# Quantised attention: bytes and head stacks turned by DMA instead of TensorE, and the score banks regrouped

## The edit

Both kinds of transposes become DMA transposes on the SyncE queue: the bytes as 16-bit words straight from `qa_r` to `qa_words`, and each head's query and key stacks (now four blocks of 32 wide, the fourth zero) to `qa_qa` and `qa_ka`. The repeat of the queries moves from VectorE to GpSimd. Bank 6 joins the scores: 1,024 keys of a tile go to one of two pairs of banks ("wide"), the other 1,024 to two of the three single banks 4, 5 and 6, one scored early and one late. For one tile in three the two single banks are not adjacent, and their exponential is two instructions. The inverse sums are turned per half head into the rows of bank 7 that the values leave free, and the outputs are normalised per half head. The loads of `ff_a` and `ff_b` move to ScalarE's queue. Some semaphores of the layer norms are merged.

```diff
+            turn_q(0)
+            turn_k(0)
+            for n in range(QT):
+                h, t = divmod(n, TT)
+                sp.wait_ge(qa_exp_wide, n + 1)
+                if n >= 3:
+                    sp.wait_ge(qa_rt_made, n - 2)
+                sp.dma_start_transpose(qa_words[:, n % 3, :, :], qa_r[:, n % 3, :].bitcast(U16)
+                                       ).then_inc(qa_words_in[n % 3], 16)
+                if t == 1 and h + 1 < HEADS:
+                    turn_q(h + 1)
+                    turn_k(h + 1)
...
+            def turn_k(h):
+
+                sp.wait_ge(qa_kt_made, h + 1)
+                if h >= 2:
+                    sp.wait_ge(qa_wide, TT * (h - 1))
+                    sp.wait_ge(qa_late, TT * (h - 1))
+                sp.dma_start_transpose(qa_ka[:, h % 2, :, :], qa_kt[:, h % 2, :, :, :].rearrange("p t a b -> p (t a b)")
+                                       ).then_inc(qa_ka_in[h % 2], 16)
...
+        def qa_wide_banks(n):
+
+            return n % 2 * 2
+
+        def qa_single_banks(n):
+
+            return 4 + 2 * n % 3, 4 + (2 * n + 1) % 3
...
-            for n in range(QT + LAG + 2):
+            qa_scores_early(0)
+            qa_scores_wide(0)
+            for n in range(QT + LAG + 3):
                 if n < QT:
-                    qa_scores(2 * n + 1)
-                if n <= QT and qa_extra(n):
-                    qa_turn(qa_extra(n))
+                    qa_scores_late(n)
                 if n + 1 < QT:
-                    qa_scores(2 * n + 2)
-                if 1 <= n <= QT:
-                    qa_turn(("r", n - 1))
+                    qa_scores_early(n + 1)
                 if LAG <= n < QT + LAG:
                     qa_values((n - LAG) // 2, (n - LAG) % 2)
+                if n + 1 < QT:
+                    qa_scores_wide(n + 1)
+                if n >= 8 and n % 4 == 0:
+                    qa_turn_z(n // 4 - 2)
...
-            qa_maximum(0)
-            for n in range(QT + 1):
+            qa_max_early(0)
+            qa_max_wide(0)
+            for n in range(QT + 2):
                 if n < QT:
-                    qa_maximum(2 * n + 1)
+                    qa_max_late(n)
                     qa_bias(n)
                 if n + 1 < QT:
-                    qa_maximum(2 * n + 2)
...
-                if n >= 1:
-                    qa_take_words(n - 1)
...
+            for n in range(QT):
+                if n >= 9 and n % 4 == 1:
+                    qa_take_out(n // 4 - 2)
                 act.wait_ge(qa_nb_made, n + 1)
...
+                if n >= 3:
+                    act.wait_ge(qa_words_in[n % 3], 16 * (n // 3))
+                qa_exp_singles(n)
+                wide = qa_wide_banks(n)
+                qa_exponent(n, psum[:, wide:wide + 2, :].rearrange("p a b -> p (a b)"), 0, 1).then_inc(qa_exp_wide, 1)
...
             def spread_words(n):
 
-                pool.wait_ge(qa_taken, qa_no["r", n])
                 p = n // 2
+                pool.wait_ge(qa_words_in[n % 3], 16 * (n // 3 + 1))
                 if n % 2 == 0 and p >= 3:
                     pool.wait_ge(qa_pv, 2 * (p - 2))
```

More of the change, by code:

```diff
@@ L19 @@
 U8 = mybir.dt.uint8
-U32 = mybir.dt.uint32
+U16 = mybir.dt.uint16
 ALU = mybir.AluOpType
@@ L87, in decoder_program @@
         y_added = [sem(f"y_added{i}") if i not in (4,) else None for i in range(SUB)]
-        var_made = [sem(f"var_made{i}") for i in range(SUB)]
-        std_made = [sem(f"std_made{i}") for i in range(SUB)]
+        var_made, std_made = sem("var_made"), sem("std_made")
         x_normed = [sem(f"x_normed{i}") for i in range(SUB)]
@@ L121, in act_std @@
             for half in range(2):
-                act.wait_ge(var_made[i], half + 1)
+                act.wait_ge(var_made, 2 * i + half + 1)
                 nc.scalar.activation(std[:, half * TB:(half + 1) * TB],
                                      meanvar[:, half * TB:(half + 1) * TB, 1], ACT.Sqrt,
-                                     bias=eps_ln[:, :]).then_inc(std_made[i], 1)
+                                     bias=eps_ln[:, :]).then_inc(std_made, 1)
         sa_wq = at("sa_wq", WA, [P, FT, D])
@@ L204, in decoder_program @@
         qa_sm = at("qa_sm", WA + 35.625, [P, 2, HEADS])
[L205 to L213, removed]
+        qa_nsq = at("qa_nsq", WA + 36, [P, TT, HEADS])
+        qa_mx = at("qa_mx", WA + 36.5, [P, 2, TT, 3])
+        qa_m = at("qa_m", WA + 36.75, [P, 2, TT])
+        qa_nb = at("qa_nb", WA + 37, [P, 2, TT])
+        qa_zp = at("qa_zp", WA + 38, [P, 3, TT, 3])
+        qa_z = at("qa_z", WA + 37.5, [P, 2, TB])
+        qa_rz = at("qa_rz", WA + 37.75, [P, 2, TB])
         qa_q, qa_q_out = sem("qa_q"), sem("qa_q_out")
@@ L241, in decoder_program @@
[L241 to L246, removed]
+        qa_ints, qa_kt_made, qa_qrep_made = sem("qa_ints"), sem("qa_kt_made"), sem("qa_qrep_made")
+        qa_qa_in = [sem(f"qa_qa_in{j}") for j in range(2)]
+        qa_ka_in = [sem(f"qa_ka_in{j}") for j in range(2)]
+        qa_words_in = [sem(f"qa_words_in{j}") for j in range(3)]
@@ new lines, in decoder_program @@
+        qa_wide, qa_early, qa_late = sem("qa_wide"), sem("qa_early"), sem("qa_late")
+        qa_max, qa_nb_made, qa_zp_zero = sem("qa_max"), sem("qa_nb_made"), sem("qa_zp_zero")
+        qa_exp_narrow, qa_exp_wide = sem("qa_exp_narrow"), sem("qa_exp_wide")
+        qa_rt_made, qa_pv, qa_oz = sem("qa_rt_made"), sem("qa_pv"), sem("qa_oz")
+        qa_rz_made, qa_rzrep_made, qa_zt, qa_of_made = (sem(f"qa_{x}") for x in ("rz_made", "rzrep_made", "zt", "of_made"))
+        LAG = 5
+        QC = HEADS * HALF
@@ L250, in decoder_program, with qa_chunk, qa_out_rows @@
+        def qa_wide_banks(n):
+            return n % 2 * 2
+        def qa_single_banks(n):
+            return 4 + 2 * n % 3, 4 + (2 * n + 1) % 3
+        def qa_chunk(n, late):
+            early_bank, late_bank = qa_single_banks(n)
+            return 2 + int((early_bank < late_bank) == late)
+        def qa_out_rows(hc):
+            o, z = 2 * hc % 4 * HD, (2 * hc + 1) % 4 * HD
+            return slice(o, o + HD), slice(z, z + HD)
         ff_a = at("ff_a", WB + 8, [P, FT, ARROWS * RANK])
@@ L586, in _ @@
             pe.wait_ge(qa_v_made, KT)
[L588 to L620, removed]
@@ L622, in qa_scores, with qa_score @@
-            def qa_scores(u):
-                n, c = u // 2, u % 2
-                h, t = divmod(n, TT)
[L626 to L629, removed]
+            def qa_score(n, b, k):
+                h, t = divmod(n, TT)
+                return mm(bank(b), qa_qa[0:3 * HD, h % 2, t, :],
+                          qa_ka[0:3 * HD, h % 2, k * 4:k * 4 + 4, :].rearrange("p a b -> p (a b)"),
+                          start=True, stop=True)
@@ new lines, in qa_scores_early, with qa_scores_late @@
+            def qa_scores_early(n):
+                h, t = divmod(n, TT)
+                if t == 0:
+                    pe.wait_ge(qa_qa_in[h % 2], 16 * (h // 2 + 1))
+                    pe.wait_ge(qa_ka_in[h % 2], 16 * (h // 2 + 1))
+                if n >= 2:
+                    pe.wait_ge(qa_exp_narrow, n - 1)
+                qa_score(n, qa_single_banks(n)[0], qa_chunk(n, False)).then_inc(qa_early, 1)
+            def qa_scores_late(n):
+                if n >= 1:
+                    pe.wait_ge(qa_exp_narrow, n)
+                qa_score(n, qa_single_banks(n)[1], qa_chunk(n, True)).then_inc(qa_late, 1)
@@ L630, in qa_scores, with qa_scores_wide @@
+            def qa_scores_wide(n):
+                if n >= 2:
+                    pe.wait_ge(qa_exp_wide, n - 1)
                 for j in range(2):
[L631 to L634, removed]
+                    ins = qa_score(n, qa_wide_banks(n) + j, j)
+                ins.then_inc(qa_wide, 1)
@@ L636, in qa_values @@
             def qa_values(p, part):
                 hc, j = p // 2, p % 2
-                h, o = hc // 2, hc % 4 * HD
-                if j == 0 and part == 0 and hc >= 4:
-                    pe.wait_ge(qa_oz, hc - 3)
+                h, o = hc // 2, qa_out_rows(hc)[0]
+                if j == 0 and part == 0 and hc >= 2:
+                    pe.wait_ge(qa_oz, hc - 1)
                 if part == 0:
@@ L644, in qa_values, with qa_turn_z @@
                 for k in range(part * 8, part * 8 + 8):
-                    ins = mm(bank(7)[o:o + HD, j * 2 * P:(j + 1) * 2 * P], qa_v[:, k, h * HD:(h + 1) * HD],
+                    ins = mm(bank(7)[o, j * 2 * P:(j + 1) * 2 * P], qa_v[:, k, h * HD:(h + 1) * HD],
                              qa_rt[:, p % 3, k, :], start=(k == 0), stop=(k == KT - 1))
                 ins.then_inc(qa_pv, 1)
-            for use in qa_uses[:3]:
-                qa_turn(use)
-            qa_scores(0)
-            for n in range(QT + LAG + 2):
+            def qa_turn_z(hc):
+                if hc >= 2:
+                    pe.wait_ge(qa_of_made, hc - 1)
+                pe.wait_ge(qa_rzrep_made, hc + 1)
+                for t in range(TB):
```

(187 more changed lines are left out.)

70 lines of the change are left out of this document (21 added, 49 removed).

## What the kernel has to compute

```python
q = _fq_sym(q * scale, axis=-1)      # integers of -127..127 times a scale, per token and head
k = _fq_sym(k, axis=-1)
v = _fq_sym(v, axis=2)               # one scale per channel
attn = jnp.einsum('bhqd,bhkd->bhqk', q, k)
attn = jax.nn.softmax(attn, axis=-1)
attn = _fq_unsigned(attn, axis=-1)   # s = max / 255, round(attn / s), 0..255
out = jnp.einsum('bhqk,bhkd->bhqd', attn, v)
return out @ Wp + bp
```

## Where the time went without the edit

| | |
|---|---|
| time, median of 3 | 2351.18 us (2350.97 to 2356.08) |
| the profiled execution's own time | 2351.71 us, span 2349.9 us |
| busy, share of the span | PE 84%, VectorE 56%, ScalarE 39%, GpSimd 17% |
| TensorE, bytes turned (L599) | 512 transposes, 110.4 us busy |
| VectorE, words copied out (L1042) | 128 copies, 87.7 us busy |

### Profiler output for the unedited kernel

How to read it: one execution, slowest core, us unless ns; L and a number is a source line. 1 busy time by engine, 2 the same in 40 slices (tenths; PEclk the granted TensorE clock), 3 DMA queues, 4 the chain that set the end, 5 groups by cost and what they waited for, 6 DMA issues and landing times.

```text
span 2349.9 us, 21748 instructions
## 1 busy us (share of the span) xinstructions
PE 1977.2 (84%) x7536; PEld 997.8 (42%) x7536; DVE 1310.7 (56%) x2574; ACT 919.0 (39%) x1681; POOL 389.7 (17%) x248
## 2 busy tenths in 40 slices
PE   8999989956666666666688998799998999979998
PEld 3466544333333333333344443333333333325885
DVE  1477564966666666666756537345454255532555
ACT  0277401155545554554522113144341344433552
POOL 1000010054444444444321001000000000003000
PEclk9999989968787877787899999799999999998999
DMA  7133200100000000000002010111210011400000
GB/s 256 41 80 70 99 0 0 48 25 1 1 0 1 1 0 1 0 1 1 0 1 100 0 59 5 40 31 41 72 35 21 10 33 39 142 22 21 1 1 36
DMA packets 23996, 78.39 MB, mean 33 GB/s; under 512 B 7504, under 2 KB 7632, under 8 KB 21072
## 3 DMA queue, kind: packets, MB, share of 16 engines
q1 hardware_dynamic: 23888, 77.01, 11.0%
HBM read 43.43 MB, written 2.10 MB: 19 GB/s over the span
## 4 chain that ended last, share of the span: by engine, by line
PE 65%; DVE 21%; ACT 9%; issue 3%; DMA 1%; SPq 1%; POOL 0%; POOLq 0%; DVEq 0%; ACTq 0%
PE psum L483 30%; PE psum L774 10%; DVE qa_mx L1025 7%; ACT qa_r L1393 6%; PE psum L645 4%; PE psum L766 4%; PE psum L632 4%; PE psum L540 3%; PE psum L748 3%; PE psum L599 2%; DVE qa_m L1032 2%; PE psum L520 2%; PE psum L529 1%; ACT qa_ka L1386 1%; DVE qa_rzrep L1052 1%
## 5 line engine op out<-in xcount | busy, mean ns | idle before, releaser
L1393 ACT ACTIVATE qa_r<-psum,qa_nb,qa_sq 128x1024 uint8<-128x1024 f32 x256 | 307.0, 1202 | 339.9 <-DVE qa_nb L1034 339.9
L1025 DVE TENSOR_REDUCE qa_mx<-psum 128x1 f32<-128x1024 f32 x256 | 312.0, 1219 | 122.5 <-PE psum L632 122.0
L1600 POOL CAST qa_rt<-qa_words 128x2048 bf16<-128x2048 uint8 x128 | 242.4, 1894 | 400.6 <-DVE qa_words L1042 294.3
L1195 DVE TENSOR_REDUCE ca_mx<-psum 128x1 f32<-128x512 f32 x256 | 173.1, 690 | 199.6 <-PE psum L748 199.6
L774 PE MATMUL psum<-ca_e,ca_v 128*64 128x512 f32 x512 | 260.8, 611 | 0.0
L599 PE MATMUL psum<-ident,qa_r 128*128 128x128 f32 x512 | 110.4, 355 | 174.9 <-ACT qa_ka L1386 113.1
L632 PE MATMUL psum<-qa_ka,qa_qa 96*128 96x512 bf16 x512 | 180.7, 460 | 83.1 <-ACT qa_r L1393 76.0
L1519 ACT ACTIVATE ca_e<-psum 128x512 f32<-128x512 f32 x256 | 149.4, 597 | 229.3 <-PE psum L766 227.9
L599 PEld LDWEIGHTS psum<-ident,qa_r 128*128 128x128 f32 x512 | 83.1, 185 | 224.9 <-ACT qa_ka L1386 128.7
L645 PE MATMUL psum<-qa_rt,qa_v 128*32 128x256 bf16 x1024 | 178.1, 334 | 0.0
L1042 DVE TENSOR_SCALAR qa_words<-psum 128x512 uint32<-128x512 uint32 x128 | 87.7, 685 | 109.8 <-PE psum L599 109.8
(11 more groups left out here) (246 smaller groups left out, 3143.1 us busy)
## 6 DMA issues: line engine op xcount, KB each, us to landing
ca_ks<-ca_kp SPq DMA_DIRECT2D x96, 128.0 KB, 2.3
ca_qs<-ca_qp SPq DMA_DIRECT2D x96, 64.0 KB, 2.0
sa_qs<-sa_high SPq DMA_DIRECT2D x32, 128.0 KB, 2.3
sa_ks<-sa_high SPq DMA_DIRECT2D x32, 128.0 KB, 2.3
qa_ctx<-in_ctx SPq DMA_DIRECT2D x1, 4096.0 KB, 13.2
ca_ctx<-in_ctx SPq DMA_DIRECT2D x2, 2048.0 KB, 10.4
me_w<-in_me_w SPq DMA_DIRECT2D x2, 2048.0 KB, 9.2
x_feat<-in_x_feat SPq DMA_DIRECT2D x2, 1024.0 KB, 8.5
```

Of the source, the lines that this page charges most:

```text
L1025: v.tensor_reduce(qa_mx[:, h % 2, t, c:c + 1], qa_pair(u), AX_X, ALU.max).then_inc(qa_max, 1)
L1195: v.tensor_reduce(ca_mx[:, i // 2, i % 2:i % 2 + 1], bank(n % 2), AX_X, ALU.max).then_inc(ca_max, 1)
L1393: s.activation(qa_r[:, n % 3, c * 1024:(c + 1) * 1024], qa_pair(u), ACT.Exp, bias=qa_nb[:, h % 2, t:t + 1], scale=qa_sq[:, t, h:h + 1], ac ...
L1600: g.tensor_copy(qa_rt[:, p % 3, :, n % 2 * P:(n % 2 + 1) * P].rearrange("p (b j) q -> p b j q", b=4), qa_words[:, n % 3, :].bitcast(U8).re ...
```

## Measured

Run time went down by 9.7%.

| | before | after |
|---|---|---|
| time, median | 2353.38 us (2350.97 to 2356.08, 4 runs) | 2123.81 us (2121.24 to 2128.16, 4 runs) |
| ratio, 95% interval | | 0.9026 [0.9006, 0.9046] |
| first to last exponential | 483.3 to 1195.2 us | 494.9 to 971.0 us |
| per tile (span of the above / 128) | 5.56 us | 3.72 us |

The change saves 230 us. The profiled executions give the same: spans of 2349.9 and 2121.8 us.

What follows compares the result with a forecast made beforehand. The prediction took a chain across engines, with no engine full, to bound the stage at 5.56 us a tile. 2351 - 225 gained + 10 for the later start = 2136, rounded to 2140 us, range 2070 to 2300.

Steps and rivals of the forecast that it cites:

- 5.56 us a tile before, set by a chain across engines and not by a full engine: Rewritten stage, 483.3 to 1195.2 us: 128 tiles at 5.56 us; no engine fills that, a chain across engines sets it.
- the ScalarE copy of 1 us between the exponentials: Stage before: stack transposes share bank 6 with the bytes and insert a ScalarE copy of about 1 us between exponentials.
- 3.8 us a tile after, 225 us gained: Changed stage: 3.8 us expected for each of 128 tiles, 1.76 us less per tile, 225 us gained.
- The loop of two tiles: Changed stage: wide scores through maxima, bias, narrow exponential and values to wide scores two tiles on, about 7.2 us.
- The engine loads: Changed stage, per tile: VectorE 3.35 us, ScalarE about 3.0, GpSimd 2.9, TensorE towards 3.6 at the low clock.
- The start of the stage 10 us later: Before the stage: memsets and query repeat on GpSimd, then two DMA transposes, return about 10 us of the gain.
- The open price: SyncE queue, ten transposes a head, one double: 256 KB price unknown; at 4 us, 5.5 us a tile and nothing won.
- the slower outcome: Transposes at 5 us per 256 KB: queue needs 55 us a head, 6.9 a tile, kernel about 2520 us; slower chance 0.13.

## Afterwards

### Why the time came out as forecast, and what the forecast had missed

**Main cause.** The kernel is 230 us faster (2353.4 to 2123.8 us) chiefly because TensorE no longer stops at PSUM bank 6. Before, TensorE's turn of a tile's exponent bytes needed the bank in which a head's query or key stack waited for ScalarE's copy, and that copy stood in ScalarE's order behind an exponential which waited for the bias. It did so 45 times and TensorE idled 157 us there; the 45 tiles concerned took 7.67 us each, the others 4.46. In the kernel before, moving that copy ahead of the exponential, with every transpose left where it was, made 2201.5 us: 152 us from one line of order, against the 230 of the whole change, and those tiles fell to 4.01 us while the others got no faster. Moving only the stacks to DMA gave 146 us, only the bytes 166; both, with the score banks left in their old pairs, 198. The effects do not add, since either one ends the same wait. The run with only the bytes on DMA gained its 166 us with the copy still between the exponentials and a granted clock of 0.83 against 0.80, so neither the copy's own 1 us nor the clock is the main cause.

**The rest of the gain**, about 78 us beyond the moved copy, needs the change: the regrouped score banks give 31 us of it (2154.7 without them). The other part, some 47 us (2201.5 to 2154.7), is stacks, bytes, word copies, the repeat of the queries and the inverse sums off their old places together; it was not split further.

**5.56 us a tile before, set by a chain across engines and not by a full engine**: right as a mean, and no engine was full (VectorE, put at 3.5 us a tile, is the fullest at 3.75, 479.8 / 128). The forecast named the ScalarE copy of 1 us between the exponentials and the shared bank, but gave them no price of their own and took all tiles for alike. This is the step that missed. It treated the gain as work taken off the engines' loops; the runs showed a wait that fell on 45 tiles, 7.67 us against 4.46. With all transposes on DMA and the old score banks, the byte turns put back on TensorE, into an empty bank, cost nothing (2149.6 against 2154.7 us), though partly because the granted clock rose with them, from 0.84 to 0.96.

**3.8 us a tile after, 225 us gained**: 3.72 us and about 236. The loop of two tiles was put at 7.2 us, the forecast allowed 7.6, and it is 7.4. The engine loads came out below the forecast: VectorE 3.0 us a tile instead of 3.35 (386.3 / 128), ScalarE 2.7 instead of 3.0, GpSimd 2.6 instead of 2.9. TensorE is at 2.5 us, where 3.6 was put for a low clock; the clock granted in the stage was 0.92, up from 0.80. With every engine below its forecast load and the tile still at 3.72 us, more of it is waiting than the forecast's loop says. The chain of the changed stage, read back from its end, also passes through steps that loop left out: GpSimd's spreading of the words 13.8% and the landing of their transposes 10.3%. So the nearness of 3.72 to 3.8 does not show that the loop was added up rightly; its terms were not tested one by one.

**The start of the stage 10 us later, for memsets, the query repeat and two DMA transposes**: 11.6 measured (483.3 to 494.9), but these steps by themselves are worth 3.6 of it (486.9 with the loads out of the way); memsets and repeat take 2.1 us together. The other 8 us came from two 2 MB loads, which the change issues beside the first transposes and which the forecast's term does not hold, so that its size was right by luck. Issuing the loads late gained nothing in the end (2128.5 us), as they then delayed transposes at the other end.

**The open price, a 256 KB DMA transpose, at worst 4 to 5 us**: it holds the queue for 1.23 us and lands in 2.8. Nine of those and a double one (median 1.65 us) are about 13 us of a head's 30, so the queue is not what fills the loop, and the slower outcome (5 us each) did not come.

**What is not settled**: how much of each step is the granted clock, which rose in most of the faster kernels (0.80 before, 0.83 with the bytes alone on DMA, 0.84 with all transposes on DMA and the old score banks, 0.87 with the stacks alone, 0.92 with the moved copy and in the changed kernel). The 31 us of the regrouped banks above all may be in part the step from 0.84 to 0.92.

### What to carry to other kernels

Where two kinds of work share one buffer, look at where the copy that frees it stands in its engine's order: a copy behind an instruction that waits stops the other user and all behind it. List who waited for such copies and how often before pricing the work itself; the cheapest repair may be to move one line. A gain that two parts of a change can each bring alone must not be summed, and a bulk load beside a stream of latency-bound transposes costs them time wherever it runs in that stream; whether it is free in a stretch without them was not run here. A mean per tile can hide two kinds of tiles: list the time of each tile before explaining the mean.

### What the runs showed of the hardware

With all transposes on DMA and the old score banks, four more 32-bit transposes per tile on TensorE raised its mean granted clock in the stage from 0.84 to 0.96, between the two levels of 1.2 and 2.4 GHz, and so paid for themselves: 2149.6 us with them, 2154.7 without. They took 282 ns each on average (median 272). The Trainium skill, "TensorE: Matmul & The Clock Gate", section "Part 4: PE-mode transpose", says that the full clock does not engage in TensorE's transpose mode; in this mix of transposes and matmuls the measurement says otherwise.

A DMA transpose of 256 KB that normally holds its queue for 1.23 us lands late when 2 MB loads from another queue run beside it: the first of the stage was issued at 472.5 us, with two such loads, and GpSimd, which waited for it to land, went on at 487.9, 15.4 us later instead of the usual 2.8. The 512 KB transpose behind it held its queue for 9.34 us; without the loads it held it for 1.64.
